# Sorted tiles of a first network beside the first queries, ahead of the first attention body, in a two-layer gated attention kernel

**Profile.** How to read it: one execution, slowest core, us unless ns; L and a number is a source line. 1 busy time by engine, 2 the same in 40 slices (tenths; PEclk the granted TensorE clock), 3 DMA queues, 4 the chain that set the end, 5 groups by cost and what they waited for, 6 DMA issues and landing times.

```text
span 579.8 us, 8164 instructions
## 1 busy us (share of the span) xinstructions
PE 455.6 (79%) x2753; PEld 352.8 (61%) x2753; DVE 316.1 (55%) x797; ACT 211.1 (36%) x494; POOL 112.0 (19%) x125
## 2 busy tenths in 40 slices
PE   2668979758757788871789998997897567999796
PEld 1333435324345566671669997997896546778675
DVE  1886244545637566636761575367251146555595
ACT  1113344433412477730302532441443053444232
POOL 6541000000530000045000002000507373000540
PEclk9988779785858599995759997999998687999999
DMA  6999200000210122131000001000302343321221
GB/s 175 304 286 377 75 0 1 1 1 0 74 50 23 29 81 69 33 111 32 1 0 1 1 2 52 5 0 1 110 2 92 109 114 108 97 82 47 83 74 36
DMA packets 35863, 39.70 MB, mean 68 GB/s; under 512 B 6096, under 2 KB 33152, under 8 KB 35568
## 3 DMA queue, kind: packets, MB, share of 16 engines
q1 hardware_dynamic: 31104, 30.01, 16.5%
q0 software_dynamic: 4720, 9.18, 6.3%
HBM read 28.96 MB, written 12.91 MB: 72 GB/s over the span
## 4 chain that ended last, share of the span: by engine, by line
PE 56%; DVE 18%; issue 6%; ACT 6%; another core or an unknown queue 2%; DMA 2%; POOL 1%; SPq 0%; DVEq 0%; ACTq 0%; POOLq 0%
PE bank L1459 8%; PE bank L1573 7%; PE bank L1597 5%; PE bank L1408 4%; PE bank L1386 4%; DVE negm L1942 4%; PE bank L1445 3%; PE bank L1418 3%; PE bank L1447 2%; PE bank L1446 2%; PE bank L1134 2%; DVE gu_all L1872 2%; PE bank L1149 1%; PE bank L1473 1%
## 5 line engine op out<-in xcount | busy, mean ns | idle before, releaser
L1459 PE MATMUL bank<-kv,probs 128*128 128x65 f32 x512 | 65.0, 271 | 2.8 <-ACT probs L998 2.8
L1459 PEld LDWEIGHTS bank<-kv,probs 128*128 128x128 f32 x512 | 63.1, 193 | 2.9 <-ACT probs L998 2.9
L998 ACT ACTIVATE probs<-bank 128x512 f32<-128x512 f32 x64 | 38.1, 597 | 52.6 <-PE bank L1447 47.5
L711 POOL TENSOR_TENSOR W<-w_in,W 128x512 fp32r<-128x512 f32 x24 | 30.4, 1294 | 82.9 <-ACT W L1032 81.4
L1942 DVE TENSOR_REDUCE negm<-bank 128x2 f32<-128x512 f32 x64 | 41.8, 689 | 4.9 <-PE bank L1418 4.7
L1826 DVE RECIPROCAL over<-over 128x256 bf16<-128x256 bf16 x12 | 21.0, 1751 | 39.3 <-ACT over L871 39.3
L1597 PE MATMUL bank<-W,hTs 128*128 128x256 f32 (+1 forms) x210 | 33.4, 295 | 8.3 <-DVE hTs L2101 3.9
L1597 PEld LDWEIGHTS bank<-W,hTs 128*128 128x128 f32 x210 | 28.3, 191 | 18.8 <-DVE hTs L2101 9.7
L1447 PE MATMUL bank<-negmT,ident_r 128*128 128x256 f32 x128 | 37.0, 289 | 0.0
L1408 PE MATMUL bank<-f2s,Mq 128*128 128x256 f32 x192 | 31.6, 328 | 6.7 <-DVE f2s L1927 3.8
L1573 PE MATMUL bank<-W,xT 128*128 (+1 forms) x114 | 33.9, 436 | 1.8 <-DVE xT L2055 1.8
(11 more groups left out here) (240 smaller groups left out, 1014.2 us busy)
## 6 DMA issues: line engine op xcount, KB each, us to landing
xs<-early_go SPq DMA_DIRECT2D x2, 2432.0 KB, 16.2
xin<-xs SPq DMA_DIRECT2D x38, 128.0 KB, 2.1
ys<-y SPq DMA_DIRECT2D x19, 128.0 KB, 2.0
w_q<-in_wq SPq DMA_DIRECT2D x2, 1024.0 KB, 13.5
w_o<-in_woT SPq DMA_DIRECT2D x1, 2048.0 KB, 25.8
w_in<-in_L_ffn_Wg SPq DMA_DIRECT2D x8, 256.0 KB
w_in<-in_L_ffn_Wu SPq DMA_DIRECT2D x8, 256.0 KB
w_in<-in_L_ffn_Wd SPq DMA_DIRECT2D x8, 256.0 KB
```

The lines of the kernel that those rows point to most:

```text
L711: done(pool.tensor_tensor(w1_matrix(e, m, 1), w_in[:, k % NWIN].rearrange("p (c i) -> p c i", c=IC), w1_matrix(e, m, 0).bitcast(F32), ALU. ...
L998: done(act.activation(flat(pT[:, n % 3]), bank_st(n)[:], ACT.Exp), "p_ready")
L1459: ins = pe.matmul(bank_v(h // 2)[:, at:at + DC + 1], pT[:, n % 3, lt, t * P:(t + 1) * P], kv[:, b * T + lt], start=(lt == 0), stop=(lt == 1))
```

**Old kernel.**

| what | value |
|---|---|
| time, median of 3 runs (lowest to highest) | 582.99 us (581.63 to 593.55) |
| the profiled execution, its own time | 581.63 us |
| its span | 579.8 us |
| TensorE busy | 455.6 us (79%) |
| VectorE busy | 316.1 us (55%) |
| ScalarE busy | 211.1 us (36%) |
| GpSimd busy | 112.0 us (19%) |

**Computes.**

```python
x = x + tanh(g_xattn[0]) * L0_xattn(ctx, ctx, masks, layernorm(x), Wq, bq, Wk, bk)   # softmax(q k^T * values)
x = x + tanh(g_ffn[0])   * L0_ffn(layernorm(x), ...)    # shared expert + top 2 of 8 experts, bfloat16
x = x + tanh(g_xattn[1]) * L1_xattn(layernorm(x), ctx, ...)   # 16 heads on a latent of 64, float32
x = x + tanh(g_ffn[1])   * L1_ffn(layernorm(x), ...)    # top 2 of 8 experts, float32

# L0_ffn, per expert:   he = sigmoid(x @ wg.T) * (x @ wu.T);  y += weight * (he @ wd.T)
# L1_xattn:  q_big = (x Wq) w_kc_q;  scores = (q_big W_qr) (kv_rope W_kr)^T
#            out = (softmax(scores) kv_rope) w_kc_kv Wo
```

**Patch.** The order up to the second body is redone; the output product becomes a stage of its own; the fold's turned product goes to the other half of bank 5, so that the next product into bank 7 waits for ScalarE's copy (`mt_sb`) and not for VectorE's low half (`m_lo`); in the sorted tiles the addition of one moves from VectorE to a copy with bias on ScalarE; the first queries alternate between banks 1 and 2 instead of 5 and 6; some loads (cx, cos, sin, W0) and the zero fill of the sorted rows are issued later.

```diff
 def run_all(...)
...
     take(scores, 2)
+    take(fo)
     take(sh[0])
...
     take(fo)
-    take(sh[0], None)
-    take(fo)
+    take(sh[0])
+    take(d0)
+    take(sh[0])
     for b in range(1, B):
...
         take(sh[b])
+        take(fo)
         take(d0)
-        take(fo)
         take(sh[b])
         take(d0)
         take(sh[b], None)
+    take(plan0(), None)
     take(fo)
-    take(plan0(), None)
+    take(d0, NE + 1)
     take(ks, None)
-    spread(d0, NE + 3, fo, 4)
     take(d0, None)
+    spread(q[0], 6, fo, 4)
     take(fo, None)
-
+    take(q[0])
+    take(t0)
+    spread(q[0], 8, t0, SORTED - 4)
     take(q[0], None)
-    take(t0)
-    spread(v[0], 13, t0, SORTED + 3)
-    take(v[0], 5)
+    take(t0, 4)
+    spread(v[0], 4, t0, 3)
+    take(v[0], 2)
     take(t0)
     take(q[1])
+    take(v[0])
     take(t0)
     take(q[1])
+    spread(v[0], 4, q[1], 4)
+    take(t0)
+    spread(v[0], 6, q[1], 4)
+    take(v[0], None)
+    spread(q[1], 4, o[0], 4)
+    take(q[1], None)
     take(t0, None)
-    take(v[0], None)
-    take(q[1], None)
+    take(o[0], None)
...
 def bank1(b, i):
-    return bank[5 + (b * FILLS1 + i) % 2]
+    return bank[1 + i % 2] if b == 0 else bank[5 + (b * FILLS1 + i) % 2]
...
 def fold_out():
-    return bank[7][:, 0:H].rearrange("p (c k) -> p c k", c=HC)
+    return bank[5][:, H:2 * H].rearrange("p (c k) -> p c k", c=HC)
...
 # fold on TensorE, of_d
-                        pe.wait_ge(S_["m_lo"], p)
+                        pe.wait_ge(S_["mt_sb"], p)
...
 # tiles0 on ScalarE
                         done(act.activation(eg0[:, s % 2, 0:I0], gu0[:, s % 2, 0, 0:I0], ACT.Exp, scale=-1.0), "eg0_exp")
+                        own(act, "eg0_exp")
+                        done(act.activation(eg0[:, s % 2, 0:I0], eg0[:, s % 2, 0:I0], ACT.Copy, bias=1.0), "eg0_ready")
...
 # tiles0 on VectorE
-                        dve.wait_ge(S_["eg0_exp"], s + 1)
-                        done(dve.tensor_scalar(e, e, 1.0, None, ALU.add), "dve_step")
-                        own(dve, "dve_step")
+                        dve.wait_ge(S_["eg0_ready"], s + 1)
...
 # tiles0 on TensorE
-                pe.wait_ge(S_["mT_sb"], 1)
-                pe.wait_ge(S_["m_ready"], NH)
+                pe.wait_ge(S_["g_lo"], 4)
                 pe.wait_ge(S_["x2_ready"], 1)
```

More of the change, by code:

```diff
@@ L68, in spread, with run_all @@
         take((a, b)[s])
-def run_all(attn0, fold, keys, share, dense0, plan0, tiles0, queries, body, ffn1_head, weights, plan, tiles):
+def run_all(attn0, fold, keys, share, dense0, plan0, tiles0, queries, body, output, ffn1_head, weights, plan, tiles):
     scores, fo, ks, d0, t0, w = attn0(), fold(), keys(), dense0(), tiles0(), weights()
     sh = [share(b) for b in range(B)]
-    q, v = [queries(b) for b in range(B)], [body(b) for b in range(B)]
+    q, v, o = [queries(b) for b in range(B)], [body(b) for b in range(B)], [output(b) for b in range(B)]
     heads = [ffn1_head(b) for b in range(B)]
     take(scores, 2)
+    take(fo)
     take(sh[0])
@@ L105, in run_all @@
         take(sh[b], None)
+    take(plan0(), None)
     take(fo)
-    take(plan0(), None)
+    take(d0, NE + 1)
     take(ks, None)
-    spread(d0, NE + 3, fo, 4)
     take(d0, None)
+    spread(q[0], 6, fo, 4)
     take(fo, None)
+    take(q[0])
+    take(t0)
+    spread(q[0], 8, t0, SORTED - 4)
     take(q[0], None)
-    take(t0)
-    spread(v[0], 13, t0, SORTED + 3)
-    take(v[0], 5)
+    take(t0, 4)
+    spread(v[0], 4, t0, 3)
+    take(v[0], 2)
     take(t0)
     take(q[1])
+    take(v[0])
     take(t0)
     take(q[1])
+    spread(v[0], 4, q[1], 4)
[4 more added lines that the diff above has]
+    take(q[1], None)
     take(t0, None)
-    take(v[0], None)
-    take(q[1], None)
+    take(o[0], None)
     for b in (1, 2):
-        spread(v[b], 8, q[b + 1], 4)
+        take(v[b])
+        if b > 1:
+            spread(v[b], 2, o[b - 1], 3)
+            take(v[b])
+            take(o[b - 1], None)
+            spread(v[b], 3, q[b + 1], 2)
+        else:
+            spread(v[b], 6, q[b + 1], 2)
         take(heads[b - 1])
-        spread(v[b], 4, q[b + 1], 4)
+        spread(v[b], 5, q[b + 1], 5)
         take(heads[b - 1])
-        spread(v[b], 4, q[b + 1], 4)
+        spread(v[b], 4, q[b + 1], 5)
         take(heads[b - 1], None)
@@ L134, in run_all @@
         take(w, 1 + b // 2)
-    take(v[3], 5)
+    take(v[3])
+    spread(v[3], 2, o[2], 3)
+    take(v[3])
+    take(o[2], None)
+    take(v[3])
     take(heads[2])
@@ L145, in run_all @@
     take(v[3], None)
+    take(o[3], None)
     t = tiles()
@@ L195, in flamingo @@
         values0 = [early_go[:, 2304 + n * 512:2816 + n * 512].rearrange("p (t h) -> p t h", t=T) for n in range(2)]
-        zero = early_go[:, 3328:3328 + H]
+        zero = sb("zero", [P, H])
         probs = sb("probs", [P, 3 * T * S])
@@ L398, in flamingo @@
                   "chosen0_ready rank0_ready slots0_ready table0_ready xT0_ready xT0_sb gu0_ready gu0_sb eg0_exp he0_ready "
-                  "hT0_ready hT0_sb d0_ready y0_sb acc0_ready "
+                  "hT0_ready hT0_sb eg0_ready d0_ready y0_sb acc0_ready "
                   "q_ready q_hi q_split s_ready m_ready mT_ready mT_sb sT_ready p_ready pv_ready ctx_ready "
@@ L443, in bank1 @@
         def bank1(b, i):
-            return bank[5 + (b * FILLS1 + i) % 2]
+            return bank[1 + i % 2] if b == 0 else bank[5 + (b * FILLS1 + i) % 2]
         def wait_fill1(pe, b, i):
             n = b * FILLS1 + i - 2
-            if n >= 0:
+            if b == 0 and i < 2:
+                pe.wait_ge(S_["de_sb"], 8)
+            elif b == 1 and i < 2:
+                pe.wait_ge(S_["y0_sb"], SORTED)
+            else:
                 pb, k = divmod(n, FILLS1)
@@ L580, in _ @@
             load(sp, w_sd[0:I0 - P, 1, :], d["sdT"][P:I0, :], "shared")
-            load(sp, cx, d["ctx_512"].rearrange("b (t p) c -> p (b t) c", p=P), "cx")
-            load(sp, cos, d["cos"].rearrange("(t p) c -> p t c", p=P), "cx")
-            load(sp, sin, d["sin"].rearrange("(t p) c -> p t c", p=P), "cx")
             for g in range(2):
@@ L591, in _ @@
                     load(sp, w_kr[:], d["kr"], "qr_kr")
+                    load(sp, cx, d["ctx_512"].rearrange("b (t p) c -> p (b t) c", p=P), "cx")
+                    load(sp, cos, d["cos"].rearrange("(t p) c -> p t c", p=P), "cx")
+                    load(sp, sin, d["sin"].rearrange("(t p) c -> p t c", p=P), "cx")
             load(sp, tri[:], d["tri"], "kkv_wo")
@@ L601, in _ @@
             for dst in (xs0, xs):
+                sp.wait_ge(S_["eb_sb"], 4)
                 sp.dma_start(dst.rearrange("(n p) h -> p n h", p=P), zero[:, None, :].to_broadcast([P, SORTED, H])).then_inc(zeroed, 16)
@@ L675, in _ @@
             load(pool, mask_k.rearrange("p b k -> p (b k)"), d["mask_k"].to_broadcast([P, B * S]), "mask")
-            done(pool.memset(zero, 0.0), "zero_set")
+            done(pool.memset(zero[:], 0.0), "zero_set")
             done(pool.memset(neg_half[:], -0.5), "pool_step")
@@ L680, in _ @@
             done(pool.tensor_scalar(mask_kf, mask_k, MASKED, None, ALU.mult), "mask_f")
-            load(pool, W0e[:, :, 0:GU0], d["w0"][:, :, 0:GU0], "w0_gu")
-            load(pool, W0e[:, :, GU0:WE0], d["w0"][:, :, GU0:WE0], "w0_d")
-            load(pool, perm_c[:], d["perm_c"], "w0_d")
             own(pool, "mask_f")
@@ L782, in rotate @@
                 done(pool.tensor_tensor(kvv[:, :, :, 0:DC], kvv[:, :, :, 0:DC], rv, ALU.add), "rope_step")
+            load(pool, W0e[:, :, 0:GU0], d["w0"][:, :, 0:GU0], "w0_gu")
             rstd_of(0)
             rotate()
+            load(pool, W0e[:, :, GU0:WE0], d["w0"][:, :, GU0:WE0], "w0_d")
+            load(pool, perm_c[:], d["perm_c"], "w0_d")
             for b in range(1, B):
@@ L788, in _ @@
             scatter0(1)
+            rstd_of(0)
             scatter0(2)
-            rstd_of(0)
             scatter0(3)
@@ L900, in fold @@
                         done(act.activation(eb_s[s % 2], bank[5][:, 0:H], ACT.Copy), "eb_sb")
-                    if s >= 3:
-                        act.wait_ge(S_["m_fold"], s - 2)
-                        done(act.activation(m_of(0, s - 3), fold_out(), ACT.Copy), "m_hi")
                     if 1 <= s < NP + 1:
@@ L913, in fold @@
                         done(act.activation(mt_s[:, (s - 2) % 2], bank[7][:, 0:H], ACT.Copy), "mt_sb")
+                    if s >= 3:
+                        act.wait_ge(S_["m_fold"], s - 2)
+                        done(act.activation(m_of(0, s - 3), fold_out(), ACT.Copy), "m_hi")
                     yield
@@ L917, in fold @@
                     if n == 0:
-                        act.wait_ge(zeroed, 32)
                         act.wait_ge(S_["max0"], B)
@@ L1006, in body, with output @@
                         yield
-                if b == B - 1:
+            def output(b):
+                for _ in range(4):
                     yield
@@ L1071, in tiles @@
                     yield
```

(63 more changed lines are left out.)

**Estimate beforehand.** Up to the second body the kernel was taken as bound by chains between engines, not one engine; 33 us saved (109 against 142), less 4 for the gather, plus 8 for the fold, gave 37 us: 546 us, range 529 to 566.

**Outcome.** Run time went down by 6.3%.

| what | before | after |
|---|---|---|
| time, median of 12 runs (lowest to highest) | 582.49 us (575.11 to 593.60) | 543.74 us (540.17 to 547.62) |
| ratio, with its 95% interval | | 0.9374 (0.9325 to 0.9424) |
| the profiled execution, its own time (its span) | 581.63 us (579.8) | 542.21 us (540.4) |
| TensorE, VectorE, ScalarE busy | 455.6, 316.1, 211.1 us | 439.4, 310.3, 217.6 us |

Faster by 38.7 us, inside the range of 529 to 566 us. Ratios here leave disturbed runs out while medians hold all runs; the kernel before spreads by some 3%, so the ratio of an experiment with few runs has a wide interval, and the times at which its trace reaches the same instruction say more.

What follows compares the result with a forecast made beforehand.

Steps and rivals of the forecast that it cites:

- The reordering of tiles and body: From first to second queries: tiles beside maxima, first body beside gather and second queries; 33 us saved, 4 given back.
- The fold, forecast 8 us: Fold stage: turned product in another bank removes TensorE's 17.9 us wait for VectorE's low half; half counted, 8 us.
- The tiles and the first body, forecast 33 less 4 us: First queries to end of second queries: 109 us against 142, 33 saved, less 4 for the gather's latency.
- The part of the queries ahead of the tiles: First queries that stay alone before the tiles start: some 17 us.
- tiles and maxima together: The 19 sorted tiles run beside the first queries' maxima: 50 to 53 us for both.
- the copy of 349 ns per tile: Sorted tiles: ScalarE gains a copy of about 349 ns while VectorE loses a 206 ns addition.
- it paces the tiles: Sorted tiles: ScalarE's longer chain sets their pace; at most 3.2 us each, much of it on ScalarE.
- The third term: Rest of first body with second queries: 52 us read from next body, less head, output and early steps, about 40.
- The gather's latency, forecast 4 us: At the gather: a few microseconds of latency stay because every engine works in order; 4 us given back.
- The strongest way to the other side: Tiles stall maxima and body, gather's 25 us gap stays whole: about 582 us; within 2% had 0.10, slower 0.04.

**Why the prediction was right, and which of its terms were not.**

The forecast was 546 us from 582.99; 543.74 was measured. The sum came out, but by luck, since two errors of over 20 us cancelled. The reordering of tiles and body was forecast at 29 us and brought 8.0; all the rest was forecast at 8 and brought 30.8 (582.49 to 551.72 us, the changed kernel with the old order from the first queries' maxima on). The main cause of the measured gain is a loop of in-order waits between three engines in the stretch of the fold, the shared experts and the dense experts, ahead of everything that the title of the change speaks of. Two small parts of the change cut it: one puts the fold's turned product into another bank, so that TensorE waits for ScalarE's copy and not for VectorE's low half of Mq; the other lets VectorE take each reciprocal of the dense experts one step later. In the kernel before, with the old order and only those two put in, the time fell from 581.73 to 553.29 us, 28.4 us of the 38.7 by the medians, and 3.4% (1.9 to 4.9) of 6.3% by the ratios. Taken out of the changed kernel they cost 19.1 us. So they are half to three quarters of the gain, depending on what else is there.

- **The fold, forecast 8 us: the failed step.** The prediction took half of TensorE's wait of 17.9 us for the low half of Mq and held the rest to be passed on to the router's chain. Of the idle time that was right. In the stretch from 60 us to the count of places, with the turned product in the other bank alone TensorE's idle time fell by 8.6 us, from 18.0 to 9.3, and the rest became waits of 5.3 us for a copy of ScalarE and 3.4 us for the router. Two things were put at nothing. VectorE computed the low half late because each reciprocal of the dense experts stood ahead in its queue and waited for ScalarE, 39.3 us in all; the change takes that reciprocal one step later, and the prediction did not price this part. With the turned product in the other bank alone the first queries started 16.0 us sooner, with the later reciprocals alone 15.7 us, with both 27.9 us (138.3 against 166.2). And the waits had a second price, in clock: TensorE's matmuls in that stretch, nearly the same number, took 63.1 us at a granted clock of 0.79, between the two levels of 1.2 and 2.4 GHz, 56.7 us at 0.86 with the bank alone, and 48.7 us at 1.00 once both parts were in. So of the 29.8 us by which the stretch became shorter (81.0 to 51.2) 15.4 were idle time and 14.4 were matmuls at the faster clock.
- **Why neither cut is enough.** TensorE waited for the low half on VectorE, VectorE's queue stood at a reciprocal for ScalarE, ScalarE's queue stood at the router's exponential for VectorE, with the next dense tile and the high half of Mq behind it. Without TensorE's wait, VectorE still stood 18.5 us at the reciprocals; without the early reciprocals, TensorE still waited 5.6 us for the low half. With both put back into the changed kernel, and all of its new order kept, it took 562.79 us instead of 543.74, and the waits of 14.3 us (TensorE) and 33.8 us (VectorE) were there again. So the order alone does not cure it, the two parts do.
- **The rule behind the loop.** The Trainium skill, page "TensorE: Matmul & The Clock Gate", section "Architectural detail: the array is 16× 32×32, not 1× 128×128", says that ScalarE's and VectorE's queues are strictly first in, first out. The trace agrees: the router's subtraction at 79.07 us came behind a reciprocal that VectorE had waited 5.48 us to start.
- **The tiles and the first body, forecast 33 less 4 us: mis-sized.** Two of its three terms held. The part of the queries ahead of the tiles was forecast at 17 us and took 17.9; tiles and maxima together were forecast at 50 to 53 and took 52.1. ScalarE does gain the copy of 349 ns per tile and is busy 39.5 us of the 52.1; that it paces the tiles, as forecast, is not shown, since TensorE is busy 41.8 us there. The third term, the rest of the first body with the second queries, was forecast at about 40 us, with 4 more for the gather, and took 62.4 (202.0 to 264.4 us), of which TensorE was busy 48.1. It was read from the second body with the third queries, 52 us, less the head and the output. The output of batch 0, however, was only moved into this stretch, some 7.7 us of matmuls, and only three head steps of the body fit beside the last tiles. With the order from the first queries' maxima on put back the changed kernel took 551.72 us: the reordering is worth 8.0 us where 29 were forecast. With only that output moved back into the second body it took 544.50 us, so where the output stands does not matter.
- **What ate the expected gain** shows in the stages. Beside the maxima the tiles run at a granted clock of 0.73, where beside the body they had 0.96 (0.95 in the run with that order put back); the queries left alone then had 0.61, and beside the body TensorE now has 0.90. The body's matmuls used to lie in the tiles' gaps for little more time (61.0 us for tiles and body, 52.1 for tiles and maxima); taken out, they need time of their own.
- **The gather's latency, forecast 4 us.** TensorE's idle wait ahead of the second queries' transposes fell from 11.8 to 6.2 us, not to nothing; only a few steps of the body were put there. A second stop comes behind it: the additions of the next gathered batch stand ahead of the maxima in VectorE's queue, and TensorE waits 3.6 us.
- **The strongest way to the other side,** a gather's gap left whole and no gain, did not come about. With the old order from the first queries' maxima on, TensorE still waited 10.9 us at the gather, and that kernel took 551.72 us: most of the gain lies ahead of the first queries and does not depend on the gather.
- **What stays open.** The shares depend on the order in which the parts are put in. The order ahead of the first queries, the later loads, the queries' banks and the tiles' sum on ScalarE were not tried one by one. All of them together brought 1.6 us where the two parts were there already and the order from the maxima on was the old one (553.29 to 551.72 us). Without the two parts the whole rest of the change brought 17.1 us; less the 8.0 us of the reordering, by estimate some 9 of them fall to these. So the order ahead of the first queries and the two parts seem to remove in part the same waits, which no run separates. From the third body to the end the profiled execution after takes 4.8 us longer than before (230.1 against 225.3 us), in part at a lower granted clock (0.89 against 0.94 from the last body's end on); that was not followed up.

TensorE's waits behind the gather, 202 to 264.4 us, in the kernel after, on which the points on the gather rest; L1113 holds the transposes of the second queries, L1456 their scores for the maxima:

```profile
PE bank L1113 <- DVE f L1664: 6.2, 1, 6.2
PE bank L1456 <- DVE negm L1972: 3.6, 1, 3.6
```

the same transposes in the kernel before, in TensorE's timeline, with the wait ahead of them in brackets,

```profile
270.15 1.12 PE L1083 MATMUL bank<-ident,f 128*128 128x128 f32 x4 [11.76 <-DVE f L1635]
```

and ScalarE's group of the added copy beside the exponential in the tiles, 149.9 to 202 us (busy, mean of one in ns, idle before): the copy costs what the prediction took from the exponential's row.

```profile
L976 ACT ACTIVATE gu_all<-gu_all 128x176 bf16<-128x176 bf16 x19 | 6.6, 349 | 0.6
L974 ACT ACTIVATE gu_all<-gu_all 128x176 bf16<-128x176 bf16 x19 | 6.6, 349 | 0.6
```

**What to carry to other kernels.**

Where several stages are interleaved on engines that work in order, look in the waits for an engine that stands long at an instruction that nobody needs yet, and ask what stands behind it: a wait of 17.9 us on TensorE had a root in one of 39.3 us on VectorE, and taking that instruction one step later gained 13.9 us by the medians, after a new wait of 7.0 us at the end of the stage. Where waits feed each other, look for a second place to cut: here each cut alone gave about half of what both gave. And price such a wait as its idle time plus the clock that went with it, here 15.4 and 14.4 us. Before forecasting what a stage gains when another is taken out from under it, count the time that the second one will need elsewhere, with everything that is moved there.

**What the runs showed of the hardware.**

Idle gaps of 1.3 to 8.1 us in a stretch of matmuls went with a lower granted clock that cost almost as much again. The same stretch of 264 to 267 matmul records had 18.0, 9.3, 6.2 and 2.5 us of idle time in four kernels, a granted clock of 0.79, 0.86, 0.90 and 1.00, and 63.1, 56.7, 57.3 and 48.7 us of busy time. From the first of them to the last that is 15.4 us less idle time and 14.4 us less busy time; between the two in the middle the busy time does not follow the clock. The Trainium skill, page "TensorE: Matmul & The Clock Gate", section "Part 1: The HAM clock gate", says that the slow clock is the default and that activity lifts it; the rows agree, the least idle stretch being the only one at 1.00.
